# Two layers of cross-attention on one core: the row maxima of four heads turned in one step, and step orders for eight kinds of items

### Which function is being tuned?

```python
def layer(query, key_value, Wq, bq, Wk, bk, Wv, bv, Wo, bo, gamma, beta):
    Q = split_heads(query @ Wq.T + bq)            # 8 x 16 x 224 x 32
    K = split_heads(key_value @ Wk.T + bk)        # 8 x 16 x 750 x 32
    V = split_heads(key_value @ Wv.T + bv)
    attn = softmax(einsum('bhqd,bhkd->bhqk', Q, K) / sqrt(32))
    ctx = merge_heads(einsum('bhqk,bhkd->bhqd', attn, V))
    x = ctx @ Wo.T + bo + query
    return layernorm(x, eps=1e-5) * gamma + beta

x = layer(x, ctx_1024, *layer0)
x = layer(x, ctx_1024, *layer1)
```

### What was edited?

One M per unit replaces M0 and M1. It turns the maxima of all four heads (`row_max` now holds the four heads of a half of the queries side by side), ScalarE writes four rows over all four heads of `q_stack`, and four selector rows of `k_stack` pick the head's own. M and the rows belong to the first slot in which the unit's X steps run, so X0 waits for the maxima of all four heads. The tables now hold orders for eight kinds of items (32 slots in place of 12), all rewritten. In the last item's tail VectorE takes half of the low parts of the exponentials as before, in another order. The two halves of a result are each stored when they are ready.

The tables are cut to some of their lines here: for PE the slots of the former inner items and of the tail's first two, then those of the new inner items of layer 0 (kind 2) and of the tail (kind 7); for ACT two slots of each.

```diff
+PHASES = [0, 1, 2, 2, 2, 2, 2, 3, 4, 5, 6, 6, 6, 6, 6, 6, 7]
 PE_STEPS = table(
...
-    "X0 V0 M1 X1 Y9 X2 S0 Y10 V1 Y11 X3 S1 Y0 X4 Y1 X5 S2 K0 S3 K1 M0 Y2 Y3 X6 X7 S4 Y4 Q T0 X8 Y5 Y6 X9 S5 T1 V2 S6 X10 Y7 X11 Y8 S7",
-    "V0 X0 V1 M1 X1 Y9 Y10 S0 Y11 X2 X3 Y0 S1 K0 X4 S2 Y1 X5 Y2 X6 S3 Q M0 K1 Y3 S4 X7 Y4 Y5 X8 S5 X9 V2 S6 X10 X11 Y6 Y7 S7 Y8",
-    "Y9 V0 X0 M1 V1 X1 Y10 X2 S0 Y11 X3 K0 S1 X4 X5 Y0 Y1 S2 K1 S3 X6 Y2 X7 Y3 M0 Q X8 S4 Y4 V2 S5 X9 X10 Y5 Y6 S6 Y7 X11 Y8 S7",
-    "V0 X0 X1 M1 Y9 Y10 Y11 S0 V1 X2 S1 K0 X3 S2 Y0 K1 S3 X4 V2 Y1 X5 M0 Q X6 S4 Y2 Y3 Y4 S5 X7 X8 O0 S6 X9 Y5 Y6 Y7 X10 S7 X11 O1 Y8",
...
-    "M1 X0 X1 Y9 S0 Y10 X2 Y11 X3 S1 Y0 S2 X4 X5 Y1 Y2 S3 X6 Y3 X7 M0 X8 Y4 S4 X9 Y5 S5 X10 Y6 Y7 S6 Y8 X11 S7 V0 V1 K0 K1 T0 Q V2 T1",
-    "X0 X1 Y9 Y10 Y11 X2 X3 Y0 X4 M1 Y1 X5 Y2 X6 Y3 X7 Y4 X8 Y5 X9 Y6 X10 Y7 X11 Y8 V0 V1 S0 S1 K0 S2 S3 Q M0 K1 S4 S5 V2 S6 S7",
...
+    "M Y9 V0 X0 Y10 X1 S0 V1 X2 X3 Y11 Y0 S1 K0 S2 K1 X4 S3 X5 Y1 Y2 X6 S4 Q X7 Y3 Y4 T0 S5 Y5 X8 V2 S6 X9 X10 T1 Y6 S7 X11 Y7 Y8",
+    "Y9 M V0 X0 V1 X1 S0 X2 Y10 Y11 Y0 X3 S1 K0 X4 Y1 S2 Q X5 S3 Y2 X6 Y3 X7 S4 K1 S5 Y4 X8 Y5 Y6 S6 X9 X10 V2 S7 X11 Y7 Y8",
+    "Y9 V0 M V1 X0 Y10 Y11 X1 S0 X2 K0 S1 Y0 X3 Y1 X4 S2 K1 X5 Y2 S3 X6 Q Y3 S4 X7 X8 V2 Y4 S5 Y5 X9 Y6 X10 S6 Y7 Y8 X11 S7",
+    "V0 Y9 M V1 Y10 S0 X0 X1 Y11 K0 X2 S1 X3 K1 S2 V2 X4 X5 Y0 Y1 S3 Y2 Q S4 X6 Y3 X7 Y4 Y5 X8 S5 O0 S6 X9 X10 Y6 Y7 S7 X11 O1 Y8",
...
+    "M S0 X0 Y9 X1 Y10 S1 Y11 X2 X3 S2 Y0 X4 Y1 S3 X5 Y2 S4 X6 Y3 X7 S5 X8 Y4 X9 Y5 S6 X10 Y6 X11 S7 Y7 Y8",
+    "M Y9 Y10 Y11 X0 X1 X2 X3 Y0 X4 Y1 X5 Y2 X6 Y3 X7 Y4 X8 Y5 X9 Y6 X10 Y7 X11 Y8",
+    "Y9 Y10 Y11",
+    "O0 O1")
 ACT_STEPS = table(
...
-    "M1 V0 X0 X1 A1 V1 X2 X3 X4 K0 X5 P0 X6 M0 K1 Q X7 X8 X9 X10 A0 X11 V2 P1 P2 P3",
-    "M1 V0 X0 X1 V1 A1 X2 K0 X3 K1 X4 P0 M0 V2 X5 P1 X6 X7 Q X8 P2 X9 P3 X10 X11 A0",
...
+    "V0 M X0 A1 V1 X1 X2 K0 X3 X4 K1 X5 X6 Q X7 V2 X8 X9 X10 X11 A0",
+    "V0 M X0 X1 A1 V1 X2 K0 X3 K1 P0 X4 X5 P1 X6 V2 X7 X8 Q P2 X9 X10 P3 X11 A0",
...
         def at(self, g):
 
-            return g + UNITS * (1 - self.first + self.tail)
+            return g + UNITS * PHASES[self.lo]
 
         def exists(self, g, lag):
 
...
             kind, n = step[0], int(step[1:] or 0)
             if kind in "KQV":
                 return not self.tail
-            if kind in "SH" or kind == "M":
-                return self.exists(g, 1 + n if kind == "M" else 1) if kind != "H" or n else not self.tail
+            if kind == "M":
+                return self.exists(g, 2)
+            if kind in "SH":
+                return self.exists(g, 1) if kind != "H" or n else not self.tail
             if kind in "XYAB":
                 if kind == "B":
                     return not self.first and g == 3
...
         stage = [sb("stage_hi", [P, SKV + SQ], F32R), sb("stage_lo", [P, SKV + SQ], F32R)]
         k_stage = [t[:, 0:SKV] for t in stage]
         q_stage = [t[:, SKV:SKV + SQ] for t in stage]
-        row_max = sb("row_max", [P, 2, 2, 2], F32R)
+        row_max = sb("row_max", [P, 2, GROUP], F32R)
         pv_sb = sb("pv_sb", [VCOLS, 2, PAIR])
         pv_wide = sb("pv_wide", [P, 3, SQ])
         a_hi = sb("a_hi", [P, UNITS, SQ], F32R)
...
                     sp.dma_start(flat(rows)[:, SKV + PIECE:SKV + PIECE + P], identity).then_inc(consts_loaded, 16)
 
             sp.wait_ge(zeroed, 3)
-            for j in range(2):
+            for j in range(GROUP):
                 r = 3 * DK + j
-                flags = bass.AP(q_ones.tensor, q_ones.offset, [[SKV + SQ, 1], [0, GROUP], [1, SKV]])
-                dst = k_stack[r:r + 1, :, :, :].rearrange("r b (j i) n -> r (b j) i n", i=2)[:, :, j, :]
-                sp.dma_start(f32(dst), f32(flags)).then_inc(selectors_loaded, 16)
+                flags = bass.AP(q_ones.tensor, q_ones.offset, [[SKV + SQ, 1], [0, 2], [1, SKV]])
+                sp.dma_start(f32(k_stack[r:r + 1, :, j, :]), f32(flags)).then_inc(selectors_loaded, 16)
 
             def store_result(it, count):
 
-                sp.wait_ge(out_ready, count)
                 dst = out[it.i - 2 - B] if it.lo > B + 1 else x1[it.i - 2]
                 for t in range(2):
+                    sp.wait_ge(out_ready, count - 1 + t)
                     sp.dma_start(dst[t * QH:(t + 1) * QH, :], y_sb[0:QH, t, :]).then_inc(out_stored, 16)
 
             for turn in range(2):
...
 
                 j, qt = divmod(t, 2)
                 wait(pe, max_done, v * (2 * GROUP) + t)
-                if t % GROUP == 0:
-                    wait(pe, maxima_placed, v * 2 + t // GROUP)
+                if t == 0:
+                    wait(pe, maxima_placed, v)
                 q = q_stack[0:3 * DK, b, j, qt * QH:(qt + 1) * QH]
                 nc.tensor.matmul(sc[0:QH, 0, 0:SPAN], q, k_stack[0:3 * DK, b, j, 0:SPAN], start=True, stop=True)
                 nc.tensor.matmul(sc[0:QH, 1, 0:SPAN], q, k_stack[0:3 * DK, b, j, SKV - SPAN:SKV],
                                  start=True, stop=True).then_inc(scores_ready, 1)
 
-            def turn_maxima(v, pair):
-
-                if v == 0 and pair == 0:
+            def turn_maxima(v):
+
+                if v == 0:
                     pe.wait_ge(ident_rounded, 1)
-                pe.wait_ge(max_done, v * (2 * GROUP) + 4 * (pair + 1))
+                pe.wait_ge(max_done, v * (2 * GROUP) + 2 * GROUP)
                 for qt in range(2):
-                    mm = nc.tensor.matmul(sc[0:2, qt, SPAN:SPAN + QH], row_max[0:QH, pair, qt, :], ident[0:QH, 0:QH],
+                    mm = nc.tensor.matmul(sc[0:GROUP, qt, SPAN:SPAN + QH], row_max[0:QH, qt, :], ident[0:QH, 0:QH],
                                           start=True, stop=True)
                 mm.then_inc(maxima_turned, 1)
 
             def shifted_scores(v, c, b):
 
                 j, m = divmod(c, PER_HEAD)
-                if c in (0, 2 * PER_HEAD):
-                    pe.wait_ge(maxima_placed, v * 2 + 1 + c // (2 * PER_HEAD))
+                if c == 0:
+                    pe.wait_ge(maxima_placed, v + 1)
                 wait(pe, exp_done, v * PAIRS + (c - 1))
                 for n in range(2):
                     ks = slice((2 * m + n) * KEYS, (2 * m + n + 1) * KEYS)
...
                         if step[0] == "S":
                             scores(u - 1, n, b)
                         elif step[0] == "M":
-                            turn_maxima(u - 1 - n, n)
+                            turn_maxima(u - 2)
                         elif step[0] == "X":
                             if it.first and g == 2 and n == 0:
                                 pe.wait_ge(zeroed, 5)
-                                pe.wait_ge(selectors_loaded, 32)
+                                pe.wait_ge(selectors_loaded, 16 * GROUP)
                             shifted_scores(u - 2, n, g % 2)
                         elif step[0] == "Y":
 
...
                         act.wait_ge(stack_loaded[pair], (it.i * UNITS + g) * (16 * STACK_DMAS))
                 nc.scalar.activation(hi, src, ACT.Identity, bias=bias).then_inc(hi_done, 1)
 
-            def maxima_rows(v, pair, b):
-
-                act.wait_ge(maxima_turned, v * 2 + (pair + 1))
-                turned = sc[0:2, 0:2, SPAN:SPAN + QH].unsqueeze(1).broadcast_to([2, 2, 2, QH])
-                rows_of = q_stack[3 * DK:3 * DK + 2, b, 2 * pair:2 * pair + 2, :].rearrange("r j (t q) -> r j t q", q=QH)
+            def maxima_rows(v, b):
+
+                act.wait_ge(maxima_turned, v + 1)
+                turned = sc[0:GROUP, 0:2, SPAN:SPAN + QH].unsqueeze(1).broadcast_to([GROUP, GROUP, 2, QH])
+                rows_of = q_stack[3 * DK:3 * DK + GROUP, b, :, :].rearrange("r j (t q) -> r j t q", q=QH)
                 nc.scalar.activation(rows_of, turned, ACT.Copy, scale=-1.0).then_inc(maxima_placed, 1)
 
             def exponentials(v, c):
...
                 split_hi(n % 2, 16, kind, m, FIRST_AT[kind, m])
             act.wait_ge(consts_loaded, 32)
             nc.scalar.activation(ident[:, :], flat(rows)[:, SKV + PIECE:SKV + PIECE + P], ACT.Copy).then_inc(ident_rounded, 1)
-            act.wait_ge(selectors_loaded, 32)
+            act.wait_ge(selectors_loaded, 16 * GROUP)
             for it in items():
                 for g in range(UNITS):
                     u = it.i * UNITS + g
...
                         elif kind == "A":
                             take_products(u - 2 - n, n)
                         elif kind == "M":
-                            maxima_rows(u - 1 - n, n, (g + 1 + n) % 2)
+                            maxima_rows(u - 2, g % 2)
                         elif kind == "T":
 
                             bank, k = it.pj(g, step)
...
             def row_maxima(v, t):
                 j, qt = divmod(t, 2)
                 dve.wait_ge(scores_ready, v * (2 * GROUP) + (t + 1))
-                nc.vector.tensor_reduce(row_max[0:QH, j // 2, qt, j % 2:j % 2 + 1], sc[0:QH, 0:2, 0:SPAN],
```

(1 more changed line is left out.)

### What does the profiler show before the change?

The page is one execution under the profiler, slowest core; times in us unless marked ns, Lnnn a source line. Parts: engine busy times, 40 slices in busy tenths (PEclk is TensorE's granted clock), DMA queues, the critical chain, the costliest instruction groups (busy, mean ns, idle before and its releaser), DMA issues.

```text
span 1495.4 us, 31387 instructions
## 1 busy us (share of the span) xinstructions
PE 1441.6 (96%) x10944; PEld 1378.8 (92%) x10944; DVE 973.5 (65%) x1457; ACT 1074.5 (72%) x2354; POOL 1053.5 (70%) x936
## 2 busy tenths in 40 slices
PE   6999999999999999999999999999999999999995
PEld 5899999999999999999999999999999999999983
DVE  4466666767657576676866657666676757657564
ACT  3577777777767777777777777777777777777763
POOL 2477776768677676777767768677777767777663
PEclk9799999999999999999999999999999999999997
DMA  6557646655656646657557566556557457555532
GB/s 181 100 120 124 151 101 119 141 94 139 119 119 128 109 115 121 146 128 154 111 128 156 128 137 134 92 135 110 127 105 132 102 98 156 99 117 132 103 64 56
DMA packets 141323, 180.65 MB, mean 121 GB/s; under 512 B 43240, under 2 KB 96616, under 8 KB 141168
## 3 DMA queue, kind: packets, MB, share of 16 engines
q1 hardware_dynamic: 141168, 178.64, 57.9%
HBM read 56.64 MB, written 11.24 MB: 45 GB/s over the span
## 4 chain that ended last, share of the span: by engine, by line
PE 39%; DMA 4%; SPq 3%; ACT 2%; DVE 1%; issue 1%; POOL 1%; DVEq 0%; POOLq 0%; ACTq 0%
PE proj L545 7%; PE proj L547 7%; PE proj L546 7%; PE sc L648 5%; PE pv L663 5%; PE pv L664 4%; DMA q_stack<-stage_hi 3%; PE sc L626 3%; PE sc L627 2%; SPq L455 2%; SPq L457 1%; POOL e_lo L998 1%; DMA sums<-pv_sb 1%; ACT e_hi L793 1%; ACT e_ring L796 1%
## 5 line engine op out<-in xcount | busy, mean ns | idle before, releaser
L998 POOL TENSOR_TENSOR e_lo<-e_ring,e_hi 125x448 fp32r<-125x448 f32 x756 | 902.6, 1211 | 345.7 <-ACT e_ring L796 276.5
L865 DVE TENSOR_REDUCE row_max<-sc 112x1 fp32r<-112x752 f32 x512 | 479.8, 937 | 359.0 <-PE sc L627 357.3
L793 ACT ACTIVATE e_hi<-sc 125x448 fp32r<-125x448 f32 x768 | 420.9, 548 | 151.9 <-PE pv L664 92.0
L796 ACT ACTIVATE e_ring<-sc 125x448 f32<-125x448 f32 x768 | 424.3, 552 | 1.0 <-DVE e_lo L919 1.0
L663 PE MATMUL pv<-e_hi,v_sb 125*65 125x224 f32 x1536 | 352.4, 267 | 9.5 <-POOL e_lo L998 8.4
L664 PE MATMUL pv<-e_lo,v_sb 125*65 125x224 f32 x1536 | 350.3, 266 | 0.0
L648 PE MATMUL sc<-q_stack,k_stack 128*125 128x224 f32 x1536 | 281.5, 277 | 1.1 <-ACT e_ring L796 0.5
L648 PEld LDWEIGHTS sc<-q_stack,k_stack 128*125 128x125 f32 x1536 | 233.5, 188 | 7.1 <-ACT e_ring L796 4.6
L545 PE MATMUL proj<-w_hi,c_hi 128*125 128x256 f32 x768 | 222.1, 289 | 9.3 <-DVE w_lo L855 6.7
L663 PEld LDWEIGHTS pv<-e_hi,v_sb 125*65 125x65 f32 x1536 | 210.1, 137 | 16.3 <-issue 13.8
L547 PE MATMUL proj<-w_lo,c_hi 128*125 128x256 f32 x768 | 217.5, 283 | 0.0
(11 more groups left out here) (80 smaller groups left out, 2200.7 us busy)
## 6 DMA issues: line engine op xcount, KB each, us to landing
k_stack<-stage_hi SPq DMA_DIRECT2D x256, 187.5 KB, 4.4
k_stack<-stage_lo SPq DMA_DIRECT2D x128, 187.5 KB, 4.9
raw<-in_ctx_t SPq DMA_DIRECT2D x62, 375.0 KB, 4.1
q_stack<-stage_hi SPq DMA_DIRECT2D x256, 56.0 KB, 4.3
pv_wide<-pv_sb SPq DMA_DIRECT2D x128, 112.0 KB, 2.6
raw<-in_w_pieces SPq DMA_DIRECT2D x28, 256.0 KB, 3.1
q_stack<-stage_lo SPq DMA_DIRECT2D x128, 56.0 KB, 4.1
pv_wide<-inverse SPq DMA_DIRECT2D x64, 112.0 KB, 2.5
```

Source lines behind the costliest of these rows:

```text
L793: nc.scalar.activation(e_hi[:, c % 4, :], src, ACT.Exp, scale=SCALE).then_inc(e_hi_act, 1)
L796: nc.scalar.activation(e_ring[0:KEYS, c % 3, :], src, ACT.Exp, scale=SCALE).then_inc(exp_done, 1)
L865: nc.vector.tensor_reduce(row_max[0:QH, j // 2, qt, j % 2:j % 2 + 1], sc[0:QH, 0:2, 0:SPAN], AX.XY, ALU.max).then_inc(max_done, 1)
L998: nc.gpsimd.tensor_tensor(e_lo[:, c % 4, :], e_ring[0:KEYS, c % 3, :], f32(e_hi[:, c % 4, :]), ALU.subtract).then_inc(e_lo_pool, 1)
```

### How fast was the old version?

| | before |
|---|---|
| time, median of 3 (us) | 1498.66 (1497.03 to 1499.75) |
| profiled execution: time, span (us) | 1497.14, 1495.4 |
| PE busy (us, share) | 1441.6, 96% |
| DVE, ACT, POOL busy | 65%, 72%, 70% |
| mean granted TensorE clock | 0.988 |
| DMA queue q1, share of 16 engines' span | 57.9% |

### What was predicted before the run?

The prediction took the kernel as bound by PE, by how many matmuls it must issue. 1498.7 - 7 (turns) - 2 (orders) gave about 1489 us, range 1479 to 1499, faster by over 0.2% at 0.80.

### Faster or slower?

Change in run time: +0.28%.

| | before | after |
|---|---|---|
| time, median of 20 runs (us) | 1498.85 (1496.21 to 1501.63) | 1502.83 (1496.17 to 1514.59) |
| ratio to before | | 1.0028 [1.0016, 1.0040] |
| profiled execution: time, span (us) | 1497.14, 1495.4 | 1499.70, 1497.6 |
| PE busy (us), matmuls | 1441.6, 10944 | 1436.0, 10816 |
| mean granted TensorE clock | 0.988 | 0.994 |

The change makes the kernel 4 us slower, outside the range given. Its times spread over 18 us where those of before spread over 5; one run of 1514.59 us makes 8 of the 18, and runs of the kernel before on another chip spread over 11 us. The profiled execution of the kernel after is 3 us faster than its median, so its trace shows only part of the difference.

A forecast was written before the change was run, and what follows sets the result against it.

The forecast's parts named there:

- PE idles only about 1% in the long stretches: Two long stretches: PE busy 446.5 of 450 and 514.9 of 520 us, so the number of matmuls issued is what counts.
- 2 us were booked as won by orders: Orders fitted to the kind of item: 1 to 3 us of inner idle time, fill and tail won; 2 in the sum.
- The 64 turns that go: On PE, one of two turns per unit goes, 16 items of 4 units, 0.11 us each: 7 us, all on the path.
- The strongest way to the other side: Chain from S7 to X0 shows 0.3 us per unit, 19 us against 9 won: about 1509 us; slower given 0.10.

### Why was the prediction wrong?

The prediction was 1489 us, faster by 9 (its own sum gives 1489.7); the kernel became 4 us slower, 1502.83 against 1498.85 us (ratio 1.0028). M is the turn of the row maxima, S a step of scores, X a step of transposed scores, Y a product with V; the old and the new orders are the tables of before and after.

**The main cause.** The rewritten step orders cost about 24 us, and the saved turn gives back about 20. With every turn left out, the old orders took 1473.8 us (ratio 0.9846 to the kernel before) and the new orders 1498.1 us (1.0008): 0.0162 of 1498.9 us, 24 us, with the same 10688 matmuls on PE and no maxima to wait for. The turns, with their row writes and waits, were worth 23 us in the old orders, two to a unit (1 - 0.9846), and 3 us in the new ones, one to a unit (1.0028 - 1.0008, uncertain by 3 us). 24 - (23 - 3) = 4 us, the measured outcome; that the sum comes out exactly is arithmetic, since the four times are all it is made of. The two parts of the change do not simply add: with the single turn put into the old orders, its first X steps moved behind it by hand, the kernel took 1519.1 us (1.0151), so with one turn the new orders are 18 us better, and without any they are 24 us worse.

**PE idles only about 1% in the long stretches, so orders alone can win back little there; then 2 us were booked as won by orders.** Here the step failed: the orders are not an item of 2 us won but the largest term, 24 us lost. The idle time was read as if it bounded what orders could lose, and it does not bound what they change: the same 10688 matmuls are recorded as busy for 1419.8 us in the old orders and for 1437.5 us with X0 and X1 moved a few steps later, so part of what an order costs hides in busy time. In that move X waited 12.9 us in all for exponentials in place of 1.1, and the kernel took 1510.7 us in place of 1473.8.

**The 64 turns that go are worth 64 x 0.11 = 7 us.** PE's own work fell about as said: 5.6 us less busy time in the profiled executions. But what a turn is worth is not its matmuls. Taking all 128 out of the old orders gave 23 us, not 14, and the 64 left in the new orders are worth 3 us, not 7. In the trace of the kernel before, M, S and X wait 6.1 us in all for maxima to be turned and written; when the turns went, these waits went, but others rose (Y's for low parts from 8.4 to 11.1 us), so where the 9 us more come from is open. In the new orders, which wait elsewhere anyway, PE may do its turns in time that it would have lost; this is argued, not shown.

**The strongest way to the other side was said to be the chain from S7, the last step of scores, over the reduction, M and the row write to X0, showing by 0.3 us in each of 64 units, 19 us.** Its outcome, slower, came true, but not by that wait. In the kernel after, M waits 4.6 us in all for the reductions (4.4 before) and X0 0.5 us for the rows. With the single turn put into the old orders the kernel took 1519.1 us, 23 us over the kernel before, about what that rival said; but there too M waited only 3.3 us and X0 0.2, and with X0 moved in the same way and no turn at all it still took 1510.7 us (1.0073), so only 12 us of it are the turn and its waits. So the steps put around M covered the chain nearly everywhere, and what the rearrangement did to all other steps was not looked at. In the kernel after, S waits 7.2 us for the loads of the stacks where it waited 1.9, and 10.6 us for reductions where it waited 6.5; X waits 4.6 us for exponentials where it waited 0.5.

**Where the 24 us lie.** With no turns, and the old orders in the twelve inner items alone, the kernel took 1486.1 us: 14 us of the price are in the orders of the inner items, 10 us in the first item, the three around the change of layer and the tail, or in the small changes of code.

**What stays open.** Which waits make up the 14 us of the inner items is not shown: S for the stacks and for reductions and X for exponentials wait 10.9 us in the old orders and 27.7 in the new ones, and still 23.6 us when the old orders are put back there. That the orders had to become worse to make room for the late M is likely, since the wait of X0 for S7's maximum is the one dependency that the single turn adds, but it is not shown. Moving X0 and X1 back to M's place in the new orders without a turn did not give the time back, it cost 7.6 us more. A kernel in which M does not depend on the eighth reduction was not tried: M writes into the two banks that the reductions read, so an M behind S7 has to be ordered behind S7's reduction whatever it turns. The Trainium skill (PSUM — Partial Sum Buffer, PSUM bank collisions raise a hardware error) says that two engines may not touch one bank of a 32-partition quadrant at once, whether or not the bytes overlap; no run here shows that.

### What carries over to other kernels?

A rewritten schedule is a term of the sum like any other, and in a kernel whose PE is 96% busy it can be the largest: here 24 us, against 20 us for the turns that were saved. A high busy share does not show that an order is safe to change. Before a step is merged with its neighbour, look what waits for it: joining two turns into one makes the first user wait for the last producer. To price a dependency and a schedule apart, leave the step out in both schedules: four times (old and new, with and without) show what one comparison cannot, and a fifth, the new dependency in the old schedule, shows whether the two simply add. Here they did not.

### What did the runs show of the hardware?

One VectorE operation has no fixed length beside GpSimd. In the view of its line in the kernel after, the last step of the layer norm, 112x512 from two SBUF inputs, takes (min/median/max ns):

```profile
L1047 DVE SCALAR_TENSOR_TENSOR y_sb<-y_sb,rstd,rows x32: 741/1296/1670, 196.9 to 1493.8; 112x512 f32<-112x512 f32 x32
```

The 1.65 us one at 1018.93 ran while GpSimd was at the low parts, and it is what held the eighth reduction back there. One at 201.63 began while GpSimd stood idle (its next low part starts at 201.97) and took 0.74 us. The reductions, which read PSUM, stay at 885 to 945 ns. The Trainium skill (SBUF — State Buffer, SBUF: two separate sides) says that VectorE and GpSimd share a pair of ports under an exclusive lock, held for the whole instruction, also for a VectorE operation with two SBUF inputs against a GpSimd one that reads SBUF. The spread of 0.93 us between the shortest and the longest, and which of them began beside a low part, agree with a wait for such a lock; no run here isolates it.

The granted clock fell for a short time in some of the slower kernels, after PE had waited. In the new orders without turns and with X0 moved back, PE's wait at one such place, and the stretches before, in and after it (columns as in the stretches above):

```profile
982.08 0.47 PE L728 MATMUL sc<-k_stack,q_stack 96*112 96x376 f32 x1 [2.34 <-DVE row_max L967]
```

```profile
976.00:979.00 3.00, 3.00 (x28) 2.96 (x27) 2.89 (x4) 2.66 (x6) 2.37 (x3) 1.00 1.04 320
983.00:985.00 2.00, 2.00 (x8) 2.00 (x7) 0.84 (x1) 0.00 (x0) 0.00 (x0) 0.50 0.41 98
987.00:990.00 3.00, 3.00 (x23) 2.97 (x22) 2.38 (x4) 1.21 (x3) 2.02 (x2) 1.00 0.02 1
```

0.50 is the lower level of 1.2 GHz in place of 2.4: PE got through 4 matmuls in a us there, and through 8 to 9 before and after. The kernel before and the old orders without turns show 1.00 from 150 to 1420 us. Such falls, read from stretches of 20 us, take about 7 us of PE's time at full clock between 60 and 1420 us in this run, and about 3 us in the new orders without turns as they are. So a lost slack costs a second time, if little: by this estimate up to 4 us of the difference between the two profiled executions, 1512.70 and 1498.44 us, is the clock's.
